# Reordering the prologue of a fused token-MLP, attention and low-rank-FFN kernel

## The edit

The loads of w2 with b2, of w1, of bias, of A and of the small columns are laid out on the host so that each is one transfer with long rows, and the identity matrix shares a transfer with the small columns. W.T's second pair of blocks is loaded earlier. w2 is centred, transposed and copied in two halves. G's first two blocks are computed with both column halves together. xa is computed turned, so that it needs no transposes. The gathers of the first two sequences read their indices in place. In step 1, VectorE does the four small steps between the two powers of beta's chain, the scaled rows are transposed inside the second half of the convolution, and the order of VectorE's and ScalarE's work changes. Two row blocks move from step 1 to step 0.

```diff
             sp.dma_start(ids_sb[:, :], ids).then_inc(ids_in, 16)
-            sp.dma_start(ident_sb[:, :], ident).then_inc(consts_in, 16)
+            sp.dma_start(consts_sb[:, :], consts).then_inc(consts_in, 16)
             load_wT(0)
-            for half in range(2):
-                sp.dma_start(w1_ld[E * half:E * half + E], w1.rearrange("(j e) n -> e j n", e=E)).then_inc(w1_in, 16)
-            sp.dma_start(aT_sb[:, :, :], aT.rearrange("(c p) n -> p c n", p=P)).then_inc(aT_in, 16)
+            sp.dma_start(aT_sb[:, :, :], aT.rearrange("p (c n) -> p c n", c=KC)).then_inc(aT_in, 16)
+            sp.wait_ge(w2T_done, 2)
+            load_wT(2)
             sp.wait_ge(rows_gathered[0], 16 * NT)
-            for c in range(2, KC, 2):
+            for c in range(4, KC, 2):
                 load_wT(c)
             sp.dma_start(bfT_sb[:, :, :], bfT.rearrange("(c p) n -> p c n", p=P)).then_inc(bfT_in, 16)
...
+                if in_step(1, g, u):
+                    pool.wait_ge(half_set, 2)
+                    pool.wait_ge(scal_step, 1)
+                    pool.tensor_tensor(inv_std[:, :], var_eps[:, :], minus_half[:, :], ALU.pow).then_inc(scal_step, 1)
+                    pool.wait_ge(scal_step, 6)
+                    pool.tensor_tensor(beta[:, :], var2_eps[:, :], minus_half[:, :], ALU.pow).then_inc(scal_step, 1)
+                    pool.wait_ge(block0_used, 1)
...
-            act.dma_start(w2c[0:E, :], w2).then_inc(w2_in, 16)
-            act.dma_start(w2c[E:EB, :], b2.to_broadcast([4, L])).then_inc(w2_in, 16)
-            for half in range(2):
-                act.dma_start(b1_col[E * half:E * half + E, :], b1).then_inc(b1_in, 16)
-            act.dma_start(pad_col[:, :], wte[VOCAB:VOCAB + 1, :].rearrange("a e -> e a")).then_inc(pad_in, 16)
-            act.dma_start(bias_row[:, :], bias.to_broadcast([4, L])).then_inc(bias_in, 16)
-            act.dma_start(er_ld[:, 0:2], coeffs).then_inc(small_in, 16)
-            act.dma_start(er_ld[:, 2:4], scales).then_inc(small_in, 16)
-
-            act.wait_ge(w2T_done, 1)
+            act.dma_start(w2c[:, :], w2).then_inc(w2_in, 16)
+            act.dma_start(w1_ld, w1.rearrange("p (j n) -> p j n", j=J)).then_inc(w1_in, 16)
+            act.dma_start(bias_row[:, :], bias).then_inc(bias_in, 16)
+
             for n, bank in enumerate((sum_ps, mix_ps)):
+                act.wait_ge(w2T_done, n + 1)
                 nc.scalar.copy(w2cT[:, 4 * n:4 * n + 4, :],
                                bank[:, 0:4 * EB].rearrange("p (c n) -> p c n", c=4)).then_inc(w2T_kept, 1)
-            act.wait_ge(b1_in, 32)
+            act.wait_ge(consts_in, 16)
             nc.scalar.activation(hbar[0:E, :], b1_col[0:E, 0:1].to_broadcast([E, P]), ACT.Tanh).then_inc(hbar_set, 1)
...
                 if back and not in_step(2, g, u):
                     tile_out(c, u, 4)
-                if front:
-                    take_tanh(0)
                 if in_step(1, g, u):
                     act.wait_ge(g_done, 2)
                     for m in range(4):
                         nc.scalar.copy(g_hi[:, 256 * m:256 * (m + 1)], o_ps[XW * m:XW * m + 4, 2, 0:256]).then_inc(g_hi_set, 1)
+                if front:
+                    take_tanh(0)
...
-            dve.wait_ge(w2_in, 32)
+            nc.vector.memset(extra[:, 0:2, :].bitcast(F32), 0.0).then_inc(extra_zeroed, 1)
+
+            dve.wait_ge(w2_in, 16)
             nc.vector.reduce_sum(w2mean[:, :], w2c[:, :], AX.X).then_inc(w2_sum, 1)
             dve.wait_ge(w2_sum, 1)
             nc.vector.tensor_scalar(w2mean[:, :], w2mean[:, :], 1.0 / L, None, ALU.mult).then_inc(w2_mean, 1)
             dve.wait_ge(w2_mean, 1)
-            nc.vector.tensor_scalar(w2c[:, :], w2c[:, :], w2mean[:, 0:1], None, ALU.subtract).then_inc(w2_centred, 1)
-
-            nc.vector.memset(extra[:, 0:2, :].bitcast(F32), 0.0).then_inc(extra_zeroed, 1)
-
-            dve.wait_ge(pad_in, 16)
+            for n in range(2):
+                cols = slice(512 * n, 512 * (n + 1))
+                nc.vector.tensor_scalar(w2c[:, cols], w2c[:, cols], w2mean[:, 0:1], None, ALU.subtract).then_inc(w2_centred, 1)
+
+            dve.wait_ge(zeros_set, 2)
+            dve.wait_ge(mom_done, 1)
+            nc.vector.tensor_copy(moments[:, E + 1:E + 2], w2mean[0:E + 1, :])
+            nc.vector.tensor_scalar(moments[:, 0:E + 1], o_ps[0:E + 1, 2, 0:E + 1], 1.0 / L, None,
+                                    ALU.mult).then_inc(mom_kept, 1)
+            dve.wait_ge(consts_in, 16)
...
-                dve.wait_ge(small_in, 32)
-                nc.vector.tensor_tensor(er_w[:, :], er_ld[:, 0:2], er_ld[:, 2:4], ALU.mult).then_inc(xa_kept, 1)
-                dve.wait_ge(xa_done, 1)
-                nc.vector.tensor_copy(xa_sb, sum_ps[0:EB, 0:ER]).then_inc(xa_kept, 1)
+                nc.vector.tensor_tensor(er_w[:, :], coeffs_col, scales_col, ALU.mult).then_inc(xa_kept, 1)
+                dve.wait_ge(xa_kept, 1)
+                dve.wait_ge(xa_done, 2)
+                for e in range(2):
+                    nc.vector.tensor_scalar(xaT_sb[:, e, :], sum_ps[:, EB * e:EB * (e + 1)], er_w[:, e:e + 1],
+                                            None, ALU.mult).then_inc(xa_kept, 1)
...
                 if in_step(0, g, u):
+                    average_row()
                     keep_xa()
-                    keep_xbar_rows()
-                    base_lo_halves()
...
+                def squares_of_a():
+
+                    dve.wait_ge(scal_step, 2)
+                    nc.vector.tensor_scalar(a_sb[pb][:, :], inv_std[:, :], 1.0, None, ALU.add).then_inc(scal_step, 1)
+                    dve.wait_ge(scal_step, 3)
+                    nc.vector.tensor_tensor(a_sq[:, :], a_sb[pb][:, :], a_sb[pb][:, :], ALU.mult).then_inc(scal_step, 1)
+                    dve.wait_ge(var_ready, 1)
+                    dve.wait_ge(scal_step, 4)
+                    nc.vector.tensor_tensor(var2[:, :], a_sq[:, :], var[:, :], ALU.mult).then_inc(scal_step, 1)
+                    dve.wait_ge(scal_step, 5)
+                    nc.vector.tensor_scalar(var2_eps[:, :], var2[:, :], 1.0, EPS, ALU.mult, ALU.add).then_inc(scal_step, 1)
+
+                if mid and not in_step(1, g, u):
+                    certify()
...
-                if mid and front:
+                if mid and front and not in_step(1, g, u):
                     keep_h_lo(0)
                     keep_h_lo(1)
                 if in_step(1, g, u):
-                    g_lo_halves()
+                    g_lo_halves((0,))
+                    squares_of_a()
+                    g_lo_halves((1,))
+                    keep_h_lo(0)
+                    add_shifts(0)
                     scale_h()
+                    g_row_lo()
+                    keep_h_lo(1)
                 if in_step(2, g, u):
                     tile_out(c, u, 5)
                     scale_h()
-                if front:
+                if front and not in_step(1, g, u):
                     add_shifts(0)
-                if in_step(1, g, u):
-                    g_row_lo()
+                if in_step(0, g, u):
+                    keep_xbar_rows()
+                    base_lo_halves()
...
                 if in_step(1, g, u):
+                    certify()
                     add_shifts(1)
...
-            pe.wait_ge(w2_centred, 1)
-            for c in range(KC):
-                bank = (sum_ps, mix_ps)[c // 4]
-                last = tr(bank[:, EB * (c % 4):EB * (c % 4 + 1)], w2c[:, P * c:P * (c + 1)], ident_sb[0:EB, 0:EB])
-            last.then_inc(w2T_done, 1)
-
-            def weight_product(c, halves):
+            for n, bank in enumerate((sum_ps, mix_ps)):
+                pe.wait_ge(w2_centred, n + 1)
+                for c in range(4):
+                    first = 512 * n + P * c
+                    last = tr(bank[:, EB * c:EB * (c + 1)], w2c[:, first:first + P], ident_sb[0:EB, 0:EB])
+                last.then_inc(w2T_done, 1)
+
+            def weight_product(c):
                 if c % 2 == 0:
                     pe.wait_ge(wT_in[c // 2], 16)
-                for n in halves:
+                for n in range(2):
                     mm(o_ps[E * n:E * (n + 1), n, :], w2cT[:, c, 0:E], wT_sb[:, c, 512 * n:512 * (n + 1)], start=(c == 0), stop=False)
             def row_product(c):
+                if c == 0:
+                    pe.wait_ge(mom_kept, 3)
                 for m in range(4):
                     last = mm(o_ps[XW * m:XW * m + 4, 2, 0:256], w2cT[:, c, E:EB], wT_sb[:, c, 256 * m:256 * (m + 1)],
                        start=(c == 0), stop=False)
                 return last
-            def xa_product(first, end):
+            def xa_product(e):
                 pe.wait_ge(aT_in, 16)
-                for c in range(first, end):
-                    last = mm(sum_ps[0:EB, 0:ER], w2cT[:, c, :], aT_sb[:, c, :], start=(c == 0), stop=(c == KC - 1))
-                return last
-
-            pe.wait_ge(w2T_kept, 2)
+                for c in range(KC):
```

(171 more changed lines are left out.)

1 line of the change is left out of this document (removed).

## The computation

```python
# x: (16, 1024) token ids
sh  = shifted_indices(idx)                  # 16 shifts, padded with id 1024
emb = wte[sh]                               # (b, t, 16 * 64)
h   = tanh(emb @ w1 + b1) @ w2 + b2         # (16, 1024, 1024)
h   = h + autocorrelation(layernorm(h))     # top 6 lags of irfft(|rfft|^2), softmax, rolled sum
y   = layernorm(h)
xa  = einsum('bsd,erd->ebsr', y, A)
upd = einsum('ebsr,eor,e->bso', xa, Bf, coeffs * scales)
out = h + y @ W.T + bias + upd
```

## Baseline

| | |
|---|---|
| time, median of 3 runs | 388.42 us (388.28 to 392.36) |
| the profiled execution's own time | 388.39 us |
| its span | 386.3 us, 6887 instructions |
| TensorE matmul busy | 372.5 us (96%) |
| VectorE / ScalarE / GpSimd busy | 278.7 / 243.7 / 214.2 us |
| chain that ended last | TensorE 85%, GpSimd 6%, issue 4% |
| granted TensorE clock, mean | 0.998 |
| HBM | 80.01 MB moved, mean 207 GB/s |

### One profiled run, no edit

How to read it: one execution, slowest core, us unless ns; L and a number is a source line. 1 busy time by engine, 2 the same in 40 slices (tenths; PEclk the granted TensorE clock), 3 DMA queues, 4 the chain that set the end, 5 groups by cost and what they waited for, 6 DMA issues and landing times.

```text
span 386.3 us, 6887 instructions
## 1 busy us (share of the span) xinstructions
PE 372.5 (96%) x1933; PEld 269.9 (70%) x1933; DVE 278.7 (72%) x607; ACT 243.7 (63%) x367; POOL 214.2 (55%) x284
## 2 busy tenths in 40 slices
PE   1999999999999999999999999999999999999994
PEld 1554677777777777777777777777777777777763
DVE  4756767786968677786868777776868687777843
ACT  2626457866767576757667676757666676665733
POOL 6744878285674747385674748474756746130500
PEclk9999999999999999999999999999999999999999
DMA  8792256455555556556455456655455456554676
GB/s 212 215 385 43 81 174 225 178 201 206 201 185 221 183 227 231 216 194 221 171 207 225 157 226 231 231 207 200 181 219 222 165 204 221 217 218 169 277 285 256
DMA packets 28514, 80.01 MB, mean 207 GB/s; under 512 B 7032, under 2 KB 8328, under 8 KB 28496
## 3 DMA queue, kind: packets, MB, share of 16 engines
q1 hardware_dynamic: 23776, 75.29, 50.4%
q0 software_dynamic: 4096, 4.20, 5.6%
q10 hardware_dynamic: 624, 0.30, 0.4%
HBM read 12.13 MB, written 67.12 MB: 205 GB/s over the span
## 4 chain that ended last, share of the span: by engine, by line
PE 85%; POOL 6%; issue 4%; ACT 1%; DMA 1%; DVE 1%; SPq 0%; POOLq 0%
PE o_ps L1186 48%; PE conv_ps L1277 13%; PE o_ps L1214 7%; PE conv_ps L1283 7%; POOL gathered L425 5%; PE sum_ps L1251 2%; PE sum_ps L1263 2%; PE mix_ps L1263 2%; PE sum_ps L1227 2%; PE et_ps L1241 2%; DMA extra<-u_lo 1%; POOL inv_std L460 0%; DMA ids_sb<-in_ids 0%; POOL beta L470 0%; PE et_ps L1232 0%
## 5 line engine op out<-in xcount | busy, mean ns | idle before, releaser
L425 POOL DMA_INDIRECT gathered<-in_wte,idx_now x128 | 127.6, 997 | 44.1 <-issue 34.3
L541 ACT ACTIVATE obuf<-o_ps,mean_sb,a_sb 128x512 f32<-128x512 f32 x128 | 99.6, 779 | 74.8 <-PE o_ps L1214 47.3
L756 DVE TENSOR_SCALAR obuf<-o_ps,a_sb,mean_sb 128x512 f32<-128x512 f32 x128 | 102.5, 810 | 51.5 <-PE o_ps L1186 26.5
L1186 PE MATMUL o_ps<-w_hi,u_hi 128*128 128x512 f32 x256 | 89.6, 431 | 0.0
L1186 PE MATMUL o_ps<-w_lo,u_hi 128*128 128x512 f32 x256 | 80.5, 395 | 0.0
L1186 PE MATMUL o_ps<-w_hi,u_lo 128*128 128x512 f32 x256 | 80.4, 395 | 0.0
L1277 PE MATMUL conv_ps<-et_hl,shift_hi 128*128 128x512 f32 x256 | 65.0, 396 | 0.0
L1277 PEld LDWEIGHTS conv_ps<-et_hl,shift_hi 128*128 128x128 f32 x256 | 47.7, 188 | 13.1 <-issue 1.2
L1186 PEld LDWEIGHTS o_ps<-w_hi,u_lo 128*128 128x128 f32 x256 | 47.9, 187 | 11.8 <-issue 0.2
L1186 PEld LDWEIGHTS o_ps<-w_lo,u_hi 128*128 128x128 f32 x256 | 48.1, 188 | 11.1
L1186 PEld LDWEIGHTS o_ps<-w_hi,u_hi 128*128 128x128 f32 x256 | 39.8, 189 | 16.3 <-issue 12.1
(11 more groups left out here) (139 smaller groups left out, 426.0 us busy)
## 6 DMA issues: line engine op xcount, KB each, us to landing
out<-obuf SPq DMA_DIRECT2D x127, 512.0 KB, 2.9
h_all<-in_wT SPq DMA_DIRECT2D x4, 1024.0 KB, 6.9
gathered<-in_wte,idx_now POOLq DMA_INDIRECT x128
aT_sb<-in_aT SPq DMA_DIRECT2D x1, 1024.0 KB
bfT_sb<-in_bfT SPq DMA_DIRECT2D x1, 1024.0 KB, 12.3
lagged<-xbar_twice SPq DMA_DIRECT2D x1, 672.5 KB, 4.9
obuf<-in_w SPq DMA_DIRECT2D x2, 256.0 KB, 8.2
out<-obuf SPq DMA_DIRECT2D x2, 256.0 KB, 2.8
```

The source lines that it names most:

```text
L425: pool.indirect_dma_start(gathered[p][:, i, :], None, wte, bass.IndirectOffsetOnAxis(ap=idx_now[p][:, i:i + 1].bitcast(U32), axis=0),).the ...
L541: nc.scalar.activation(obuf[:, q, i % 2, 0:512], o_ps[:, 2 * (i % 2), :], ACT.Identity, bias=mean_sb[pc][:, i:i + 1], scale=a_sb[pc][:, i: ...
L756: nc.vector.tensor_scalar(obuf[:, q, i % 2, 512:L], o_ps[:, 2 * (i % 2) + 1, :], a_sb[pc][:, i:i + 1], mean_sb[pc][:, i:i + 1], ALU.mult, ...
L1186: last = mm(o_ps[:, 2 * (i % 2) + n, :], lhsT, rhs[:, 512 * n:512 * (n + 1)], start=(i % 2 == 0 and f == 0), stop=(i % 2 == 1 and f == len ...
```

## Timing with the edit

Slower: a run takes 2.1% more time than it did.

The changed kernel took 398.28 us (395.45 to 398.76, four runs) beside 388.64 us before: a ratio of the means of 1.0211, with a 95% interval of 1.0169 to 1.0254. The forecast of 387.0 us, 1.4 us less than before, had the wrong sign. The profiled execution took 398.54 us, with a span of 396.7 us against 386.3.

A forecast was written before the change was run, and what follows sets the result against it. TensorE was taken to bound the kernel; matmuls alone would end the second step 2.5 to 3 us sooner, but waits and VectorE's line leave about 1.4 us of 388.4, so 387.0 us, range 385.2 to 388.6.

The forecast's parts named there:

- its load is one transfer instead of two (0.5 us sooner, by estimate): Start, first transpose waiting 7.17 us for the centred w2: loading w2 as one transfer brings it 0.5 us sooner.
- the 0.4 us counted for centring in halves: Start: centring w2 in two halves lets TensorE begin another 0.4 us sooner and hides a copy.
- 1.7 us saved by pairing the blocks' halves: Matmuls at 11.03 us: pairing the halves and keeping the moments ahead of the pad columns returns about 1.7 us.
- The prediction's sum: Whole kernel: the change saves about 1.4 us of 388.4, so 387.0 us.
- half a block and then a stand-still: Two matmuls at 11.03 us, 1.97 us against 1.94 for eight: one half runs alone, then TensorE stands until moments are kept.
- the 7.5 given: VectorE after the copy at 42.38 us: about 7.5 us of work on end before the tanh that stood at 49.03.
- 1.3 were counted: Transpose of h, already waiting for a tanh at 30.73 us: given 1.3 us of the gain.
- 1 to 1.8 were counted: Third step's rank terms at 49.63 us, waiting for the G rows' transfers: come 1 to 1.8 us sooner.
- The way to the other side that the prediction named: VectorE's new order holds lo halves and second tanh past their old times while TensorE stands; ends at 389.3 us.

## Looking back

### Why the prediction was wrong

**The main cause.** The kernel became slower because of two things that the change did in its first 20 us, and by nothing else that the times can tell. TensorE now stands for 1.68 us at 19.7 us, waiting for a sum from VectorE, and from 20.5 us the granted clock is at half for ten microseconds. With that sum moved ahead in VectorE's list, so that TensorE stands only 0.60 us, the clock stays full and the kernel takes 391.98 instead of 398.28 us. The second is w2's load, which as one transfer of 68 rows lands 3.2 us later; with 64 and 4 rows in two transfers the kernel takes 394.50 us. With both repaired it takes 389.25 us, beside 388.90 us for the kernel before.

**The step that failed first: "its load is one transfer instead of two (0.5 us sooner, by estimate)".** Fewer transfers and longer rows were taken to be faster. The transfer's duration was never taken from a row of the same shape: before, w2 was 64 rows and b2 four more. As one transfer of 68 rows it took 7.25 us from issue to landing (0.73 to 7.98), and the first transpose came at 10.07 instead of 7.17 us. With 64 and 4 rows it came at 7.10 and, together with the earlier sum, at 7.18: neither the 0.5 us nor the 0.4 us counted for centring in halves showed. The chain of waits of the changed kernel has it as one piece:

```profile
0.73 7.25 DMA w2c<-in_w
```

In the stretch from 1.5 to 8 us, the DMA engines' busy share in 40 equal slices shows them partly idle while w2 was on its way, first the changed kernel and then the one with 64 and 4 rows:

```profile
DMA  0992013703477977989999899796998999799899
```

```profile
DMA  0149999669999966247678799798789996999988
```

Crowding alone doesn't explain it: from 2.0 to 3.3 us the DMA engines were 31% busy in the changed kernel, with w2 issued and not landed, and 99% with the four rows cut off. The Trainium skill, "DMA: Bandwidth & Descriptors", section "Why a DMA increments its semaphore by 16 and not by 1", says that a transfer issued by SyncE or ScalarE goes over the largest number of engines, up to 16, that divides the slowest dimension of its source and of its destination. By that rule 68 rows go over 4 engines and 64 rows over 16. The traces agree with it: the 68 rows raised w2's semaphore by four landings, from 7.35 to 7.98 us, and the 64 and 4 rows by twenty, all by 4.81 us. Cutting off the four rows brought w2's sum from 8.00 to 4.88 us, with w1 and A still loading beside it. The 68 rows held up the loads beside them too: of the token ids' 16 landings 12 came by 3.12 us and four from 5.81 to 6.66, where all came by 2.62 once the four rows were cut off.

**The step that was left out: the wait for w1's sum.** The prediction took the matmuls between the first products and the convolution as packed closely, and counted 1.7 us saved by pairing the blocks' halves. Half of xa had also moved ahead of the third moments product. VectorE's list copies that product's result first, and only then sums w1 for the pad column, in 1.00 us; the next matmul needs that sum. Before, half of xa ran meanwhile. The change leaves the sum at its place in VectorE's list, and it still became the last wait, 1.68 us at 19.72 us: TensorE's order was changed, and VectorE's behind that product kept its own.

**The term put at nothing: the clock.** The prediction's sum has no term for the clock and prices waits at their length. Shortening this one by 1.1 us, from 1.68 to 0.60, brought the transpose of h 5.46 us forward. In the kernel before TensorE never waited more than 0.76 us once it had begun, and from 13 us to its last matmul the clock was full. In the changed kernel xa's second half, in the stretch at half clock, took 3.52 us where the 16 records of the first half had taken 2.00, and the convolution's eight records 2.96 where they later take 2.13. With matmuls of no use put into that gap, and the sum still behind the copies, the kernel took 393.47 us instead of 398.28: what cost most was that TensorE stood still, and not that the sum was late. In its trace 1.2 us come from block products ahead of the gap that ran faster, 2.42 instead of 3.68 us; whether the other executions had that isn't shown.

**The reading of the start.** The two matmuls at 11.03 us in the kernel before, which took 1.97 us, were read as half a block and then a stand-still, worth 1.7 us together with the pairing. Rather, TensorE was at half rate there: the next two, at 13.15 us, take 1.07.

```profile
13.15 1.07 PE L1099 MATMUL o_ps<-h_all,obuf 128*64 128x512 f32 x2
```

In the changed kernel the eight records at 13.18 us take 3.68 us, and eight like them at 37.35 take 1.94. Both kernels begin so, and the later start only moves it. The view of the granted clock has 1.00 for these first stretches, so only the durations show it. The Trainium skill, "TensorE: Matmul & The Clock Gate", Part 1, says that the clock's low level is the default and that activity releases it; the first matmuls of both traces agree.

**What held.** The rest of the account was right in direction: behind the second convolution VectorE's new order takes back what the matmuls gain. From the copy's end to the second addition's end it needed 7.2 us in the changed kernel (51.40 to 58.58 us), against the 7.5 given, and the third step's transpose of h then waits 0.94 us for the tanh. But less was left to carry. With both repaired the transpose of h is 0.20 us ahead of the kernel before (30.53 against 30.73), where 1.3 were counted, and the third step's rank terms 0.72 (48.91 against 49.63), where 1 to 1.8 were counted. So where the sum had 1.4 us, the repaired kernel is even with the one before. The way to the other side that the prediction named, VectorE's new order holding the second tanh back (389.3 us), shows in that wait, but isn't what cost the 9.6 us: with that order left as changed the repaired kernel takes 389.25 us.

### What to carry to other kernels

Before merging loads, look at the row count of the merged one: 64 rows and 4 rows in two transfers landed 3 us sooner here than 68 in one. When TensorE's order is changed, read for each wait what the other engines' lists still put ahead of the thing waited for; a sum that nobody touched became the last to arrive. And a stand-still of TensorE is priced with what the clock does next: 1.1 us more of it cost over 5.

### What the runs showed that wasn't expected

Standing for 0.60 us (with the sum early) left the clock full; where TensorE stood for 1.68 or 1.75 us it fell to half for ten microseconds, in both traces with that wait. Yet it fell 0.78 and 0.44 us after TensorE had stopped, so the length of the stand alone doesn't decide it. Standing 0.62 us, with 1.55 us of matmuls of no use behind it, it fell for 3.3 us in one execution and not in three. Over all executions, the mean clock was at most 0.991 in the eight with the long wait, and at least 0.995 in 23 of the 24 with the wait shortened or filled; in the one left it was 0.987. That the wait brings the fall is shown by this count; what decides in a single execution stays open. The first rise came at different times in executions that began alike: with the first transposes at 10.07 and 10.11 us, the same eight block products took 3.68 and 2.42 us, so two executions of such a prologue can differ by over a microsecond for that alone.
